# A tile's way through the DMA transpose: three parts of four slots in place of four of three

**Profile.** One profiled execution on the slowest core, in us unless ns is written; L12 is line 12 of the kernel. 1 busy time (PEld: TensorE's weight loads), 2 busy tenths in 40 slices (PEclk: granted clock), 3 DMA queues, 4 the chain that ended last, 5 costly groups with the idle time before them and its releaser, 6 DMA issues.

```text
span 597.7 us, 11008 instructions
## 1 busy us (share of the span) xinstructions
PE 582.6 (97%) x3522; PEld 522.4 (87%) x3522; DVE 475.3 (80%) x1077; ACT 410.8 (69%) x1107; POOL 411.0 (69%) x470
## 2 busy tenths in 40 slices
PE   8999999999999999999999999999999999999996
PEld 7788987898989999898988989888888988888895
DVE  4768978778878689868898688876888688887874
ACT  3767776657877678667777677765786577776771
POOL 5186646966689665876759777786669856687760
PEclk9999999999999999999999999999999999999999
DMA  6124566765646654486533434424333443223241
GB/s 195 36 50 127 133 155 151 190 161 106 140 98 137 175 122 96 98 149 171 139 68 94 118 75 94 93 74 132 95 69 91 96 125 88 62 71 51 57 67 46
DMA packets 154283, 64.20 MB, mean 107 GB/s; under 512 B 137510, under 2 KB 151538, under 8 KB 154226
## 3 DMA queue, kind: packets, MB, share of 16 engines
q1 hardware_dynamic: 153938, 62.51, 45.0%
q10 hardware_dynamic: 288, 0.98, 0.4%
HBM read 27.15 MB, written 11.93 MB: 65 GB/s over the span
## 4 chain that ended last, share of the span: by engine, by line
PE 73%; DVE 16%; ACT 8%; issue 2%; ACTq 0%; DVEq 0%
PE tbank L875 11%; PE pv L956 8%; PE pv L957 8%; PE pv L958 8%; PE ring L743 8%; PE ring L744 7%; PE ring L745 7%; DVE mx L1165 5%; PE ring L967 5%; DVE wt_lo L1341 4%; ACT weights L1021 4%; ACT wt_hi L1131 2%; DVE attended L1216 1%; PE ring L784 1%; PE ring L751 1%
## 5 line engine op out<-in xcount | busy, mean ns | idle before, releaser
L1165 DVE TENSOR_REDUCE mx<-ring 128x1 f32<-128x512 f32 (+2 forms) x309 | 186.9, 633 | 63.6 <-PE ring L745 61.7
L1021 ACT ACTIVATE weights<-ring,neg_max 128x512 f32<-128x512 f32 (+1 forms) x285 | 184.9, 661 | 47.3 <-DVE neg_max L1180 47.1
L1131 ACT ACTIVATE wt_hi<-tbank 128x512 fp32r<-128x512 f32 x195 | 117.1, 600 | 109.3 <-PE tbank L875 73.7
L647 POOL COPY joined<-turned 128x768 uint16<-128x768 uint16 x124 | 127.4, 1061 | 53.3 <-DMA turned<-joined 53.2
L655 POOL TENSOR_TENSOR wt_lo<-joined,wt_hi 128x384 fp32r<-128x384 f32 x124 | 114.3, 943 | 51.6 <-ACT wt_hi L1119 43.5
L1341 DVE TENSOR_TENSOR wt_lo<-tbank,wt_hi 128x512 fp32r<-128x512 f32 (+1 forms) x195 | 122.5, 639 | 27.3 <-ACT wt_hi L1131 27.1
L639 POOL COPY joined<-weights 128x768 uint16<-128x768 uint16 x124 | 100.6, 834 | 44.4 <-ACT weights L1021 38.6
L956 PE MATMUL pv<-wt_hi,ctx_hi 128*128 128x384 f32 (+1 forms) x341 | 124.2, 364 | 1.5 <-DVE attended L1216 1.1
L743 PE MATMUL ring<-ctxT_hi,q_hi 128*128 128x512 f32 (+1 forms) x285 | 121.5, 426 | 1.6 <-ACT weights L1021 1.1
L957 PE MATMUL pv<-wt_hi,ctx_lo 128*128 128x384 f32 (+1 forms) x341 | 117.6, 345 | 0.0
L958 PE MATMUL pv<-wt_lo,ctx_hi 128*128 128x384 f32 (+1 forms) x341 | 117.5, 345 | 0.0
(11 more groups left out here) (157 smaller groups left out, 736.2 us busy)
## 6 DMA issues: line engine op xcount, KB each, us to landing
ctx_in<-in_ctx_dram SPq DMA_DIRECT2D x7, 704.0 KB
recip_rows<-recip_line SPq DMA_DIRECT2D x24, 192.0 KB, 3.9
q_hi<-q_store_hi SPq DMA_DIRECT2D x21, 200.0 KB, 3.1
q_lo<-q_store_lo SPq DMA_DIRECT2D x21, 200.0 KB, 3.2
q_store_hi<-stage SPq DMA_DIRECT2D x16, 200.0 KB, 2.7
q_store_lo<-stage SPq DMA_DIRECT2D x16, 200.0 KB, 3.6
q_store_hi<-stage SPq DMA_DIRECT2D x16, 150.0 KB, 2.7
q_store_lo<-stage SPq DMA_DIRECT2D x16, 150.0 KB, 3.2
```

The source lines that it names most:

```text
L647: pool.tensor_copy(words.rearrange("p (k h) -> p h k", h=2), source[:, :, :].rearrange("p (h s) r -> p h (s r)", h=2)).then_inc(joined_don ...
L1021: done = act.activation(weights[:, t % 2, START[c]:START[c] + WIDTH[c]], src[:, 0:WIDTH[c]], ACT.Exp, bias=neg_max[:, t:t + 1], accum_out= ...
L1131: act.activation(wt_hi[g % 2][:, CS * c:CS * c + CS, at:at + r], tbank[k % TBANKS][:, :, 0:r], ACT.Copy).then_inc(wt_hi_done, 1)
L1165: dve.tensor_reduce(mx[:, t, c:c + 1], src[:, 0:width], AX.X, ALU.max).then_inc(chunk_max, 1)
```

**Timings so far.**

| | before |
|---|---|
| median of three runs | 598.47 us |
| the profiled execution's own time | 599.38 us |
| its span in the profile | 597.7 us |
| TensorE matmuls busy | 582.6 us, 97% |
| VectorE busy | 475.3 us, 80% |
| ScalarE busy | 410.8 us, 69% |
| GpSimd busy | 411.0 us, 69% |
| granted TensorE clock, mean | 0.999 |
| chain of waits: TensorE, VectorE, ScalarE | 73%, 16%, 8% |

**Task.**

```python
qh = (q @ W_qs).reshape(B, 100, 16, 64)
kh = (k @ W_ks).reshape(B, 1444, 16, 64)
vh = (v @ W_vs).reshape(B, 1444, 16, 64)
attn = softmax(einsum('bqhd,bkhd->bhqk', qh, kh) / 8.0)
out = einsum('bhqk,bkhd->bqhd', attn, vh).reshape(B, 100, 1024)
out = out @ fc_w + fc_b
y = layernorm(out + q) * ln_g + ln_b
```

**Change tried.** A tile that goes by DMA is cut into three parts of four slots, and these are the chunks. There are two buffers for turned parts, not three. VectorE makes the high half of the first part and ScalarE those of the other two (before: two each). GpSimd makes the low halves of the second and third part after the first halving of the next such tile, one ahead of each further halving (before: those of the third and fourth part, both ahead of the third halving).

```diff
--- before.py
+++ after.py
@@ -49,7 +49,7 @@
 
 
 
-PARTS = 4
+PARTS = 3
 
 
 FOLD = 64
@@ -57,7 +57,7 @@
 FOLD_WIDTH = 2 * 128
 FOLD_TURNS = [range(0, 4), range(4, 6)]
 PS = SLOTS // PARTS
-TURNED_BUFS = 3
+TURNED_BUFS = 2
 
 
 SETS = [range(1, 4), range(4, 8)]
@@ -364,7 +364,7 @@
         def high_done(n, p):
 
 
-            return (dma_hi_done, n * 2 + p + 1) if p < 2 else (dma_late_hi_done, n * 2 + p - 1)
+            return (dma_hi_done, n + 1) if p < 1 else (dma_late_hi_done, n * 2 + p)
 
         def batches(body):
 
@@ -551,7 +551,6 @@
                         side_stores(*((kind, t - 1) if t else (min(b - 1, LOOP), TILES - 1)))
                         store_reciprocals(bb, gg)
                         turn_part(n, 2)
-                        turn_part(n, 3)
                         spread_reciprocals(bb, gg, bb == 0)
                     if t == CTX_STEP and kind != LAST:
                         sp.wait_ge(ctx_lo_done, b * CHUNKS + CHUNKS)
@@ -690,14 +689,11 @@
                     merged_halves()
                 for t in by_dma(kind):
                     n, g = dma_tile(b, kind, t), group_of(t)
-                    halve(b, n, t, 0)
-                    halve(b, n, t, 1)
-                    if g > 1 or (g and not first):
-
-                        low_part(n - 1, g - 1, 2)
-                        low_part(n - 1, g - 1, 3)
-                    halve(b, n, t, 2)
-                    halve(b, n, t, 3)
+                    for p in range(PARTS):
+                        if p and (g > 1 or (g and not first)):
+
+                            low_part(n - 1, g - 1, p)
+                        halve(b, n, t, p)
                     if g == 1 and not first:
                         context_halves(b, 2, first)
                     join(n, 0)
@@ -705,14 +701,12 @@
                     if g == 0:
                         context_halves(b, 0, first)
                     join(n, 2)
-                    join(n, 3)
                     if g == 0:
                         context_halves(b, 1, first)
                     low_part(n, g, 0)
-                    low_part(n, g, 1)
                     if g == NG - 1:
+                        low_part(n, g, 1)
                         low_part(n, g, 2)
-                        low_part(n, g, 3)
                     if kind in (0, 1) and g == NG - 1:
                         add_bias(kind)
             batches(body)
@@ -1114,7 +1108,7 @@
                     if t - 3 in by_dma(kind):
 
                         n, of = dma_tile(b, kind, t - 3), group_of(t - 3)
-                        for p in (2, 3):
+                        for p in (1, 2):
                             act.wait_ge(joined_done, n * PARTS + (p + 1))
                             act.activation(wt_hi[of % 2][:, PS * p:PS * p + PS, 0:P], joined[p][:, :, :], ACT.Copy)\
                                .then_inc(dma_late_hi_done, 1)
@@ -1365,7 +1359,6 @@
 
                     if t - 2 in by_dma(kind):
                         high_part(t - 2, 0)
-                        high_part(t - 2, 1)
                     next_maximum(0)
                     if t == PROJ_STEP + 2 and not first:
                         variance(b - 1, b)
```

**Outcome.** Slower: a run takes 1.3% more time than it did.

| | before | after |
|---|---|---|
| median | 598.61 us (597.53 to 599.06, 4 runs) | 606.13 us (605.85 to 606.64, 4 runs) |
| ratio to before, 95% interval | | 1.0127 (1.0116 to 1.0139) |
| span of the profiled execution | 597.7 us | 604.6 us |

The account below looks back on a forecast made before the run. The prediction took TensorE to bound the steady part; minus 1.5 us from VectorE's chain plus 0.6 us of latency gave 597.6 us, within the noise, range 594.5 to 602, with chances 0.34 faster, 0.40 the same, 0.26 slower.

Parts of the forecast that it names:

- What bounds the kernel, TensorE with 6.4 us of idle time in 520: Steady part, 60 to 580 us: TensorE busy 513.6 of 520 us, so only about 6.4 us, roughly 0.8 a batch, can be won.
- VectorE loses 0.4 us a tile, 12.6 us in all: VectorE's work in 31 tiles: one high half of 512 columns (0.69 us) for two of 384 (548 ns each) saves 12.6 us.
- ScalarE's high halves grow from 535 to 640 ns: ScalarE's two high halves a tile: each grows from 535 ns to an estimated 0.64 us, 0.2 us a tile.
- GpSimd has nine instructions for twelve and is busy less: GpSimd's copies and subtractions: nine a tile instead of twelve, its work falling by perhaps 0.5 us a tile.
- 1 to 2 us won in VectorE's chain near 345 us, by a shorter high half: Around 340 to 350 us: one chain step a batch holds a high half; 0.1 to 0.3 us saved, times eight.
- The second part's low half comes in time: Tile at 394 us: low half done near 397.1 us, TensorE needs it near 398.4 us, so no stall.
- The late second part and the late first join, 0.6 us in the sum: Added latency: first join moves from 403.4 to about 404.7 us, behind VectorE's wish at 404.36, once a batch; plus 0.6 us.
- the strongest way to slower: Late second part and third turn hold VectorE or TensorE 0.5 to 0.7 us, giving about 603 us; chance of slower 0.26.

**Why the prediction was wrong.**

I forecast 597.6 us (594.5 to 602), the same or slightly faster. Measured were 606.13 us, slower by 1.27%, outside the range.

The main cause of the 7.5 us: GpSimd's instructions hold up VectorE's small ones that read two operands from SBUF, and with three parts in place of four GpSimd's are longer and meet them at worse moments. With four kinds of these small instructions replaced or left out in both kernels, the changed one took 593.31 us and the one before 592.88: 0.4 us apart in place of 7.5. With only the subtraction for the last 36 keys replaced, it was 600.45 against 595.92, 4.5 us apart.

In what follows, `attended` is VectorE's multiplication at the end of a group, for which TensorE's next product waits, and the centring is a step of the normalisation, 100x128, once a batch.

- What bounds the kernel, TensorE with 6.4 us of idle time in 520: right, and read too comfortably. What could be won is bounded by that idle time, what could be lost is not: a TensorE that is 99% busy stands on VectorE's chain at every group's end, and a hold there goes straight through. It paused for `attended` seven times, 4.7 us in all and 1.80 at the longest, where it had been 1.1 us in five; its idle time from 60 to 580 us grew to 10.8 us.
- VectorE loses 0.4 us a tile, 12.6 us in all: this is the step that failed. It priced only the instructions that the diff names, by their columns, and put the effect on all others at nothing. The subtraction of 36x128, which the diff doesn't touch, went from 499 to 837 ns on average, 15.5 to 25.9 us, and the centring from 0.82 to 1.03 us in most batches, both behind GpSimd's longer instructions. The high half of 512 columns takes 0.43 us alone, less than my 0.69, but 825 ns on average and up to 1.52 when held. VectorE's busy time rose by 7.1 us in place of falling by 12.6. It is the untouched small ones that cost time: with them out of the way the high half was still held (23.8 us for its 31), and the two kernels were 0.4 us apart.
- ScalarE's high halves grow from 535 to 640 ns: right (641 ns).
- GpSimd has nine instructions for twelve and is busy less: right (401.5 us for 411.0, 0.3 us a tile where I had 0.5), and it misled. Fewer and longer means a longer hold each time: the subtraction that met a halving at a batch's end took 0.70 us when the halving was 0.83 and 1.05 us when it was 1.04. With each halving of the changed kernel cut into two copies, GpSimd was busy for 12 us more and the kernel took 603.06 us, 3.1 us less.
- 1 to 2 us won in VectorE's chain near 345 us, by a shorter high half: wrong, and misread. What writes `wt_hi` there, at 344.72 us, is the subtraction for the last 36 keys of a tile that TensorE turned, which the change leaves alone. The high halves that the change does touch stood in the chain that ended last only twice, at 575 us, with 1.01 us together. The stretch near 345 us lost instead: the centring in it was held for 0.2 us longer, and TensorE then paused 0.45 us for `attended` where it had paused 0.23. Even with the small instructions out of the way nothing was won: VectorE was busy for 7.0 us less in the changed kernel, which was 0.4 us slower.
- The second part's low half comes in time: right, TensorE waited for no low half of GpSimd's.
- The late second part and the late first join, 0.6 us in the sum: I named them as the strongest way to slower, 0.5 to 0.7 us once or twice a batch and 603 us. The sign was right and the mechanism, in the main, not: the queue and GpSimd do wait longer (54.9 for 28.8 us and 75.3 for 53.2), but VectorE waited for a first join only four times, 2.4 us in all, and with its small instructions out of the way the same waits (52.9 and 70.2) left the two kernels 0.4 us apart. One cost of lateness can be seen, once in the kernel: a load of `q_lo`, which stands behind turns in the same queue, was issued 0.67 us later, and TensorE waited 0.87 us for it (0.20 with the small instructions out of the way). A third buffer for turned parts gave 602.9 us, 3.2 us less, with TensorE's seven pauses for `attended` as they were.

What stays open: where the third buffer's 3.2 us come from, how much of the 3.1 us of the halvings in two copies is shorter holds, and how far lateness works by moving the moments of meeting, which no run separates. Of the last 4 us between the two pairs of runs, no run tells the shares of the minimum, the sum and the centring. And the four edits were made together in both kernels, so what is shown is that the four kinds together carry the difference.

**What to carry to other kernels.**

Before merging GpSimd's instructions into fewer, larger ones, list VectorE's instructions that read SBUF twice, and look at min/median/max of each: one whose longest is several times its shortest for the same shape is likely held, and the hold lasts as long as what is left of GpSimd's instruction, at times one more. Holds count where TensorE waits behind them: those of the high half of 512 columns, up to 1.5 us each, cost nothing that could be measured. Where such an instruction stands ahead of what TensorE waits for, take its second operand away (a reduction over two adjacent columns in place of a minimum or sum of two tensors gave the same result in 0.15 us and was held in none of 16 cases in the changed kernel) or keep GpSimd's instructions short. The busy time that falls on GpSimd says nothing of this. That which rises on VectorE is a hint and no measure: with a third buffer it rose by another 6.1 us, to 488.5, and the kernel was 3.2 us faster.

**What the runs showed of the hardware.**

- A VectorE instruction of one element a partition took 1.30 us (shortest 0.16) when it started 10 ns behind a GpSimd subtraction of 1.30 us.
- A held instruction doesn't always get in at the next end of a GpSimd instruction: the subtraction of 36x128 was held through the rest of one and all of the next, 2.30 us, and with the halvings split 2.40 us. Before the change it got in at the first end at the same place in the program, but elsewhere, at 93.61 us, it too let one end pass (1.57 us).
- The high half by VectorE, one SBUF operand, took 541 to 554 ns for 384 columns in all 62 of the kernel before, and 426 ns at its shortest for 512 columns after, though then up to 1523 ns. The cause of the first is not tested here; the Trainium skill, page "VectorE: DVE Perf Modes", section "Mode 2×_2P — use both read ports for one tensor", asks for an outermost dimension that is even, or odd and equal in source and destination, if one tensor is to be read through both ports. Three slots of a strided destination are neither, if the source, which lies in one run of 384, counts as one; four slots are even. By that rule, the traces agree, with 541 and 426 ns.
- Behind a pause of TensorE of 1.80 us its granted clock was 0.50 for 3.2 us in one execution; behind pauses of 1.77 us with three buffers and 1.89 us with split halvings, at the same place, it stayed at 1.0.
